# A mixture of 32 experts on one core: the loop over experts written out, with one test for seven of eight chunks

**Trace summary.** The page is one execution under the profiler, slowest core; times in us unless marked ns, Lnnn a source line. Parts: engine busy times, 40 slices in busy tenths (PEclk is TensorE's granted clock), DMA queues, the critical chain, the costliest instruction groups (busy, mean ns, idle before and its releaser), DMA issues.

```text
span 1107.6 us, 24599 instructions
## 1 busy us (share of the span) xinstructions
PE 944.3 (85%) x7382; PEld 704.3 (64%) x7382; DVE 696.9 (63%) x1520; ACT 413.0 (37%) x966; POOL 136.5 (12%) x129
## 2 busy tenths in 40 slices
PE   3995999999988778989888866599999997798887
PEld 1663778788764365757766646377777775465555
DVE  4444677777548414343444455478888885799995
ACT  1341666666644430101101103256666665211111
POOL 7021000000012310000000000300000000344442
PEclk9997999999968999999999997799999999899999
DMA  9788444453115620201002121645354400000000
GB/s 272 195 231 178 91 94 84 85 104 78 58 42 139 190 72 24 62 24 47 28 24 76 38 82 42 136 82 100 85 99 88 90 16 3 0 12 12 12 12 17
DMA packets 129452, 86.58 MB, mean 78 GB/s; under 512 B 52195, under 2 KB 129123, under 8 KB 129379
## 3 DMA queue, kind: packets, MB, share of 16 engines
q1 hardware_dynamic: 129378, 85.58, 33.0%
HBM read 67.52 MB, written 17.79 MB: 77 GB/s over the span
## 4 chain that ended last, share of the span: by engine, by line
issue 36%; DVE 27%; PE 21%; DMA 6%; DVEq 4%; SPq 2%; POOL 2%; ACT 1%; POOLq 0%; ACTq 0%
PE ps L827 8%; DVE ext L1226 8%; PE ps L843 3%; DMA qscr<-qsp 2%; DVE Pr L1174 2%; DVE X L1375 2%; PE ps L589 2%; DMA Qz<-mT 2%; DVE Pr L1179 2%; DVE Pr L1177 2%; DVE amh L1406 1%; DVE Pr L1428 1%; PE ps L679 1%; POOL ksp L520 1%; PE ps L614 1%
## 5 line engine op out<-in xcount | busy, mean ns | idle before, releaser
L1226 DVE TENSOR_REDUCE ext<-ps 112x2 f32<-112x750 f32 x256 | 235.5, 933 | 57.7 <-PE ps L651 55.5
L999 ACT ACTIVATE Pr<-ps 125x448 f32<-125x448 f32 x384 | 199.1, 543 | 98.5 <-PE ps L665 85.0
L827 PE MATMUL ps<-xT,wgu 128*128 128x224 f32 x672 | 143.2, 364 | 16.6 <-issue 9.2
L827 PEld LDWEIGHTS ps<-xT,wgu 128*128 128x128 f32 x672 | 122.9, 191 | 38.8 <-issue 36.9
L665 PE MATMUL ps<-Qz,Kp 98*125 98x224 f16 x768 | 131.0, 266 | 16.2 <-DMA Qz<-mT 13.8
L651 PE MATMUL ps<-Kp,Qz 96*112 96x375 f16 x512 | 124.1, 334 | 13.4 <-DMA Qz<-qscr 12.2
L665 PEld LDWEIGHTS ps<-Qz,Kp 98*125 98x125 f16 x768 | 94.7, 137 | 49.9 <-DMA Qz<-mT 19.1
L719 PE MATMUL ps<-wv,ctx 128*125 128x256 f32 x384 | 121.2, 400 | 0.5 <-ACT Vx L1005 0.5
L589 PE MATMUL ps<-ctx,wk 128*128 128x375 f32 x256 | 95.9, 523 | 28.4 <-DMA bqk<-bqk 15.1
L1071 ACT ACTIVATE Pr<-ps 128x224 f32 x84 | 30.0, 357 | 227.3 <-PE ps L827 226.7
L1359 DVE TENSOR_TENSOR Pr<-Pr,ps (+1 forms) x84 | 32.6, 388 | 125.3 <-ACT Pr L1071 124.2
(11 more groups left out here) (140 smaller groups left out, 1088.3 us busy)
## 6 DMA issues: line engine op xcount, KB each, us to landing
ctx<-ctxT SPq DMA_DIRECT2D x64, 375.0 KB, 3.8
Kp<-kscr SPq DMA_DIRECT2D x96, 187.5 KB, 4.2
kscr<-ksp SPq DMA_DIRECT2D x32, 375.0 KB, 4.3
wgu<-wgu SPq DMA_DIRECT2D x32, 256.0 KB, 2.7
Qz<-qscr SPq DMA_DIRECT2D x192, 28.0 KB, 4.0
wdn<-wdn SPq DMA_DIRECT2D x32, 128.0 KB, 2.0
qscr<-qsp SPq DMA_DIRECT2D x32, 112.0 KB, 4.0
X<-x_in SPq DMA_DIRECT2D x1, 1792.0 KB, 12.5
```

What stands on the lines that cost most here:

```text
L827: last = mm(ps[:, bass.ds((n & 1) + bank, 1), 0:CT], wgu_sb[par][:, q, EI * half_:EI * half_ + EI], xT2[:, q, c * CT:(c + 1) * CT], start= ...
L999: A(Pr[g % 2][0:KC, j, GI * t:GI * t + GI, :].rearrange("r h q -> r (h q)"), ps[0:KC, 4 + k % 2, 0:GI * S], ACT.Exp, scale=scale).then_inc ...
L1226: V.tensor_reduce(ext[0:S, 2 * p:2 * p + 2], ps[0:S, 2 * (p % 2):2 * (p % 2) + 2, 0:M], AX_X, red).then_inc(row_maximum_taken, 1)
```

**Starting point.**

- time, median of 3: 1109.3 us (1109.05 to 1110.9)
- profiled execution, its own time: 1109.39 us
- span of the profile: 1107.6 us
- granted TensorE clock, mean: 0.958
- TensorE matmul busy: 944.3 us (85%)
- VectorE busy: 696.9 us (63%)
- ScalarE busy: 413.0 us (37%)

**Reference program.**

```python
logits = x @ classifier_weight.T
scores = softmax(logits, axis=-1)
_, topk_idx = top_k(scores + e_score_correction_bias[None, :], 6)
topk_w = take_along_axis(scores, topk_idx, axis=1) * 2.5
w_full = zeros((T, 40)).at[arange(T)[:, None], topk_idx].add(topk_w)
out0 = x * w_full[:, 32:].sum(axis=-1, keepdims=True)
...
def body(out, xs):                      # for each of 32 experts
    Wgu, Wd, we = xs
    gate, up = split(x @ Wgu.T, 2, axis=-1)
    y = silu(gate) * up @ Wd.T
    return (out + we[:, None] * y, None)
```

**Modification.** The loop over the 32 experts is written out in the program for all four engines. The first chunk of every expert is computed without a test, with constant semaphore values, banks and addresses. Chunks 1 to 7 of an expert stand behind one test of one mask word, and all seven run if any token of them uses the expert; a register counts them. In that branch gate and up of a chunk and the down product of the chunk before alternate. Gate and up of a chunk share one PSUM bank, as do the two down products. There are four weight buffers; both weights of an expert are loaded when the gate and up product two experts after the buffer's last user has run.

```diff
-        wgu_sb = [sb(f"wgu{p}", [128, C2, 2 * EI]) for p in (0, 1)]
-        wdn_sb = [sb(f"wdn{p}", [128, D]) for p in (0, 1)]
+        wgu_sb = [sb(f"wgu{p}", [128, C2, 2 * EI]) for p in range(NE)]
+        wdn_sb = [sb(f"wdn{p}", [128, D]) for p in range(NE)]
...
-        def used_chunks(eng, bits, e, work):
-
-            with eng.If(bits(0, e)):
-                work(0)
-            with eng.If(bits(CH, e)):
-                for c in range(1, CH):
-                    with eng.If(bits(c, e)):
-                        work(c)
-
+        def load_mask(eng):
+
+            eng.wait_ge(mask_ready, 1)
+            word = eng.value_load(mask[0:1, 0:1])
+            return lambda e: word >> e & 1
...
+                    for e in range(NE, ER):
+                        sp.wait_ge(first_gate_up_ready, e - NE + 3)
+                        load_expert(e)
...
+                    def gate_up(e, c, bank, done):
+
+                        for half_ in (0, 1):
+                            for q in range(C2):
+                                last = mm(ps[:, bank, half_ * CT:(half_ + 1) * CT],
+                                          wgu_sb[e % NE][:, q, EI * half_:EI * half_ + EI],
+                                          xT2[:, q, c * CT:(c + 1) * CT], start=(q == 0), stop=(q == C2 - 1))
+                        last.then_inc(done, 1)
...
+                    def first_gate_up(e):
+
+                        if e < ER:
+                            pe.wait_ge(gate_up_weights_loaded[e % NE], 16 * (e // NE + 1))
+                            if e >= 2:
+                                pe.wait_ge(first_gated, e - 1)
+                            gate_up(e, 0, e % 2, first_gate_up_ready)
+
+                    def first_down(e):
+
+                        pe.wait_ge(down_weights_loaded[e % NE], 16 * (e // NE + 1))
+                        pe.wait_ge(first_gated, e + 1)
+                        if e >= 2:
+                            pe.wait_ge(first_added, e - 1)
+                        down(e, hfirst[e % 2], 4 + e % 2, first_down_ready)
...
+                    def rest_down(e, c):
+
+                        rest_n.step()
+                        n = rest_n.now()
+                        pe.wait_ge(rest_gated, n)
+                        pe.wait_ge(rest_added, n)
+                        down(e, hrest[c % 2], 6 + c % 2, rest_down_ready)
...
-                    with pe.Fori(0, ER // 2 - 1) as i:
-                        ups(i, 1, i * 16 + 16)
-                        downs(i, 0, i * 16 + 16)
-                        ups(i + 1, 0, i * 16 + 32)
-                        downs(i, 1, i * 16 + 16)
...
+                    for e in range(ER):
+                        with pe.If(in_rest(e)):
+                            for c in range(1, CH):
+                                rest_gate_up(e, c)
+                                if c == 1:
+                                    first_down(e)
+                                else:
+                                    rest_down(e, c - 1)
+                            first_gate_up(e + 1)
+                            rest_down(e, CH - 1)
+                        with pe.Else():
+                            first_gate_up(e + 1)
+                            first_down(e)
...
+                    first_gate(0)
+                    for e in range(ER):
+                        with dve.If(in_rest(e)):
+                            for c in range(1, CH):
+                                rest_gate(c)
+                                if c == 1:
+                                    first_add(e)
+                                else:
+                                    rest_add(e, c - 1)
+                            first_gate(e + 1)
+                            rest_add(e, CH - 1)
+                        with dve.Else():
+                            first_gate(e + 1)
+                            first_add(e)
```

More of the change, by code:

```diff
@@ L29 @@
 NR = 4
+NE = 4
 PE_FIRST = "R R V V R V V R W R W R R R M"
@@ L148, in build @@
         top, rsum, above, zw, zb = (sb(n, [128, B]) for n in ("top", "rsum", "above", "zw", "zb"))
-        wgu_sb = [sb(f"wgu{p}", [128, C2, 2 * EI]) for p in (0, 1)]
-        wdn_sb = [sb(f"wdn{p}", [128, D]) for p in (0, 1)]
+        wgu_sb = [sb(f"wgu{p}", [128, C2, 2 * EI]) for p in range(NE)]
+        wdn_sb = [sb(f"wdn{p}", [128, D]) for p in range(NE)]
         pow_sb = sb("pow_sb", [1, ER // 2])
         onecol = sb("onecol", [128, 1])
[L153 to L157, removed]
+        used = sb("used", [128, ER])
+        used1 = sb("used1", [1, ER])
+        words = sb("words", [1, 2])
+        iw = sb("iw", [1, 2], U32)
+        mask = sb("mask", [1, 1], U32)
         fq = sb("fq", [128, 3 * 6 * D])
@@ L166, in build @@
         spare = Pr[0][:, :, :, :].rearrange("r j h q -> r (j h q)")
-        hE = [[Pr[p][:, :, :, :].rearrange("r j h q -> r (j h q)")[:, c * CT:(c + 1) * CT] for c in range(CH)]
-              for p in (0, 1)]
-        hflat = Prs[:, :, :, :, :].rearrange("r p j h q -> r (p j h q)")
         probs, biased, gt, eq, cu, c2 = (spare[0:S, B * ET * n:B * ET * (n + 1)].rearrange("q (b e) -> q b e", e=ET)
@@ L172, in build @@
         spare1 = Pr[1][:, :, :, :].rearrange("r j h q -> r (j h q)")
+        hfirst, hrest = ([spare1[:, CT * (2 * n + p):CT * (2 * n + p + 1)] for p in (0, 1)] for n in (0, 1))
         sg, hf, qh = (spare1[:, FI * n:FI * (n + 1)] for n in range(3))
@@ L242, in build @@
         router_exps_ready = sem("router_exps_ready")
[L244 to L247, removed]
+        gate_up_weights_loaded = [sem(f"gate_up_weights_loaded{p}") for p in range(NE)]
+        down_weights_loaded = [sem(f"down_weights_loaded{p}") for p in range(NE)]
         used_by_token = sem("used_by_token")
[L249 to L255, removed]
+        used_by_chunks = sem("used_by_chunks")
+        mask_ready = sem("mask_ready")
+        first_gate_up_ready = sem("first_gate_up_ready")
+        first_silu_ready = sem("first_silu_ready")
+        first_gated = sem("first_gated")
+        first_down_ready = sem("first_down_ready")
+        first_added = sem("first_added")
+        rest_gate_up_ready = sem("rest_gate_up_ready")
+        rest_silu_ready = sem("rest_silu_ready")
+        rest_gated = sem("rest_gated")
+        rest_down_ready = sem("rest_down_ready")
+        rest_added = sem("rest_added")
         ffn_weights_loaded = sem("ffn_weights_loaded")
@@ L432, in _, with load_expert @@
                 if l == 0:
[L434 to L444, removed]
+                    def load_expert(e):
+                        sp.dma_start(wgu_sb[e % NE][:, :, :], wgu[e].rearrange("(c p) o -> p c o", p=128)).then_inc(
+                            gate_up_weights_loaded[e % NE], 16)
+                        sp.dma_start(wdn_sb[e % NE][:, :], wdn[e]).then_inc(down_weights_loaded[e % NE], 16)
+                    for e in range(NE):
+                        load_expert(e)
                     sp.wait_ge(values_projected, 2 * B)
@@ L805, in _ @@
                     pe.wait_ge(experts_xT_copied, B + 2)
-                    mm(ps[0:1, 0, 0:CH * ER], onecol[0:S, :], used[0:S, :], start=True, stop=True).then_inc(used_by_chunk, 1)
+                    mm(ps[0:1, 2, 0:ER], onecol[0:S, :], used[0:S, :], start=True, stop=True).then_inc(used_by_chunks, 1)
                     with pe.Fori(0, 2) as i:
@@ L809, in _ @@
                             project_keys(1, i * 2 + (B + par + 8), par, i * 16 + (after + 4 * 16))
-                    bits = load_masks(pe)
+                    in_rest = load_mask(pe)
                     with pe.Fori(0, 2) as i:
@@ L813, in _ @@
                             project_keys(1, i * 2 + (B + par + 12), par, i * 16 + (after + 6 * 16))
[L815 to L848, removed]
@@ L850, in _ @@
-                    ups(0, 0, 16)
-                    pe.wait_ge(keys_high_ready, 2 * B + 1)
-                    with pe.Fori(0, ER // 2 - 1) as i:
-                        ups(i, 1, i * 16 + 16)
-                        downs(i, 0, i * 16 + 16)
-                        ups(i + 1, 0, i * 16 + 32)
-                        downs(i, 1, i * 16 + 16)
-                    ups(ER // 2 - 1, 1, 8 * ER)
-                    downs(ER // 2 - 1, 0, 8 * ER)
-                    downs(ER // 2 - 1, 1, 8 * ER)
+                    pe.sem_inc(rest_added, 2)
@@ new lines, in _ @@
+                    rest_n = Tally(pe, "pe_rest")
+                    def gate_up(e, c, bank, done):
[5 more added lines that the diff above has]
+                        last.then_inc(done, 1)
@@ new lines, in down @@
+                    def down(e, h, bank, done):
+                        for v in range(CB):
+                            last = mm(ps[0:S, bank, v * D:(v + 1) * D], h[:, v * S:(v + 1) * S], wdn_sb[e % NE][:, :],
+                                      start=True, stop=True)
+                        last.then_inc(done, 1)
+                    def first_gate_up(e):
[4 more added lines that the diff above has]
```

(115 more changed lines are left out.)

**Outcome.** New time over old: 0.967, so faster.

The kernel takes 1073.9 us (median of 4, 1071.5 to 1076.0) beside 1110.1 us of the kernel before on the same chip: a ratio of 0.967, 95% interval 0.9647 to 0.9692. The profiled execution took 1073.0 us, its span is 1071.4 us.

A forecast was written before the change was run, and what follows sets the result against it. TensorE was taken to bound the expert stage: 88 chunks at 2.85 us make 251 us in place of 265 us, and the mask gives nothing, so 14 us less: 1095 us, range 1082 to 1122.

The forecast's parts named there:

- TensorE bounds the stretch, and the alternation closes its gaps: Between 389 and 656 us TensorE, busy about 230 of 267 us, sets the pace; its 37 us of gaps nearly go.
- A chunk without gaps takes 2.85 us: In the expert stage, a chunk keeps TensorE busy 2.78 us, estimated 2.85 us nearly without gaps; 88 chunks take 251 us.
- One-chunk experts go from 3.10 to 2.85 us: The 24 experts with one chunk, 3.10 us apart and 74 us together, come at the estimated 2.85 us a chunk.
- Four chunks more: Added work in the expert stage: eight experts run all seven later chunks, 88 chunks in place of 84.
- The chance of 0.30 that it would be slower: Whole kernel: slower given 0.30, beside 0.62 for faster and 0.08 for within 0.2%.
- The shorter mask gives nothing: The shorter mask computation hides behind the key projection and gains nothing.

The follow-up runs named there:

- run 1: The kernel after, with all seven gate and up products put ahead of all seven down products; 1086.6 us, ratio 0.975 to the kernel before.
- run 5: The kernel after, with down products in a row and register counts and addresses back in chunks 1 to 7; 1133.6 us, ratio 1.018 to the kernel before.
- run 6: The kernel after, alternation kept, with register counts and addresses back in chunks 1 to 7; 1096.0 us, ratio 0.985 to the kernel before.

**Why the prediction was wrong.**

The direction was right and the size was not: 14 us were forecast, 36 us came, and the 1073.9 us measured lie below the range of 1082 to 1122 us.

**The main cause of the gain.** Eight of the 32 experts run (nearly) all their chunks. In the kernel before such an expert took 24.8 us for eight chunks, in the kernel after 19.0 us, and there TensorE has no gap left. All eight together went from about 186 us (60 chunks) to 152 us (64 chunks), which is 34 of the 36 us. Two parts of the change do this together, and either of them hides most of what the other leaves. The eight chunks took 20.3 us with the down products put back into a row alone (1086.6 us in all), 19.0 us with the register counts and addresses put back alone (1096.0 us), and 23.5 us with both (1133.6 us). A test around every chunk cost the full expert nothing beside the alternation (1088.5 us) and 0.4 us without it (1109.0 us). What these totals have lost beyond the full experts lies in the one-chunk experts and at the start of the stage.

With down products in a row the pace is that of VectorE's additions: 1.08 us each with constants and 1.38 us with registers, near the 1.34 us of the kernel before, where TensorE needs 0.86 us (eight down matmuls without a gap take 1.89 us, four 1.03 us). By the silus gate and up in a row came every 1.51 us with constants (run 1), and about 1.69 us with registers (run 5, 1.51 and 1.87 us in turn), as in the kernel before (1.52 and 1.84 us). With gate and up between the down products a chunk lasts 2.38 us on TensorE, and with VectorE's register work put back it still does (run 6). Of the 5.8 us some 1.3 us are not accounted for by the two together. Left for them are tests and registers at once, the hardware loop, the two banks for gate and up and the two weight buffers, which no run put back.

**TensorE bounds the stretch, and the alternation closes its gaps:** right. Its share of busy time there went from 85 to 87% to 92 to 97%.

**A chunk without gaps takes 2.85 us:** this is the step that failed. It took 2.376 us in the 64 chunks of the full experts, which alone is 64 x 0.474 = 30 us. With that the forecast's own sum would give 14 + 30 = 44 us; one-chunk experts at 3.0 us in place of 2.85 (4 us), a stage before of 261.6 us in place of 265, and a start 1.4 us later bring it to the 36 us measured. The price came from adding the busy times of two groups, (143.2 + 90.3) / 84 = 2.78 us, and a little for gaps. But the matmuls overlap in these rows: each of gate and up is listed with 0.35 us, but 16 in a row take 3.29 us, a start every 0.20 us, and where a group follows another without a gap its first matmul is listed beside the last one of the other: in the kernel after gate and up starts at 407.40, and the down product ahead of it ends at 406.54 + 1.03 = 407.57. Where groups stand alone, their tail is in the sum as if it were work. The trace of the kernel before had the lower price in the stretches where one group ran on:

```profile
421.66 1.89 PE L843 MATMUL ps<-wdn,Pr 128*112 128x256 f32 x8
...
466.05 3.29 PE L827 MATMUL ps<-xT,wgu 128*128 128x224 f32 x16
```

Two chunks of gate and up in 3.29 us and two of down in 1.89 us give 2.59 us a chunk with two tails still in it, and so an upper bound that is already under 2.78 us.

**One-chunk experts go from 3.10 to 2.85 us:** near, but by luck, as two misses cancel: the price was too high, and the gaps did not close. Half of them come at 2.38 us; the others come late, 12 times, 13.5 us in all, and the mean is 3.0 us. Their gain is 2 us.

**Four chunks more:** right, 88 in place of 84, at 2.376 us each 9.5 us.

**The chance of 0.30 that it would be slower:** it came 36 us faster. Late chunks exist, 13.5 us of them, and whether the jumps over seven chunks make them late stays open. All twelve are the first chunk of an expert behind one that skipped its seven; eleven others behind such an expert came on time, and none was late behind an expert that ran all its chunks. With the weight loads taken away (1067.8 us in all) twelve chunks were still late, by 10.1 us, while TensorE waited for no data. What is left is "issue", time with no wait that the profile shows. Before gate and up, matmuls and weight loads together have 18.4 us of it in the kernel after, 42.0 us with tests around every chunk and 47.1 us with registers, so it is larger in these two kernels with more code; but it is 34.7 us with the down products in a row alone, where hardly any code was added. No run took the jumps away, so that they are the cause is not shown; the time to run branches, counts and waits, which also shows as "issue", is a rival that no run tells from it.

**The shorter mask gives nothing:** right as far as the totals tell; the experts began 1.4 us later, not earlier, and no run changed the mask alone.

**What to carry to other kernels.**

Price a stage that is to run without gaps from start to start in a stretch where the work already runs on, not from the sum of busy times of pipelined groups: here 2.38 us and 2.78 us. Where one engine's small operations follow another's in a row, put other work of the longer engine between them before the small ones are made cheaper: inside the full experts, beside 2.38 us of matmuls a chunk, register work was free, and in a row it cost 3.2 us an expert. Look at the short cases by themselves: here the one-chunk experts, which skip the code of seven chunks, gained 2 us in all, and what holds them was not settled.

**What was not expected of the hardware.**

The cost of added code showed outside the full experts and hardly within them. With tests or registers added inside the chunks and the alternation kept, the full experts kept 19.0 us, but the one-chunk experts and the entry into the stage lost 15 and 22 us; single waits of TensorE's matmuls at issue reached 2.7 to 7.4 us in such kernels, where the longest in the stage of the kernel after was 1.7 us. Additions whose operands are addressed by registers, with their counts and waits, came every 1.38 us in place of 1.08 us at the same 0.88 us of busy time: the cost is in none of the busy columns, only in the gaps.
